# Index patterns and level masks of a fused RWKV and expert kernel, made at other places of the program

### What does this kernel compute?

```python
mod = (_silu(c) @ wmod).reshape(8, 6, 1, -1)          # sa, ca, ga, sb, cb, gb
h = _layernorm(x) * (1 + ca) + sa
x = x + ga * time_mix(h, ...)                         # S = w*S + k v^T ; y = r (S + u k v^T)
h = _layernorm(x) * (1 + cb) + sb
x = x + gb * experts(h, ...)                          # top-2 of 8, gelu(h w1 + b1) w2 + b2
```

### What was edited?

GpSimd makes the index patterns directly behind the identity, with a semaphore count of their own. VectorE converts the patterns and makes the masks of levels 0 and 1 ahead of the modulation; the masks of levels 2 to 6 and the pair product come behind tile 0's statistics. Where the masks were, only a wait for the last fills is left.

```diff
                             pattern=[[-1, P]], channel_multiplier=1).then_inc(S["consts"], 1)
+            g.iota(expert_i[:, :], [[1, E]], base=0, channel_multiplier=0)
+            g.iota(token_i[:, :], [[TOPK * TILE, TILES], [1, SUB]], base=0, channel_multiplier=TOPK * SUB)
+            g.iota(step_i[:, :], [[0, 1]], base=0, channel_multiplier=1)
+            g.iota(block_i[:, :], [[1, NBT]], base=0, channel_multiplier=0)
+            g.memset(cum[:, :, :], 0.0)
+            g.memset(begun[:, :], 0.0)
+            g.iota(place, [[0, H * SUB], [1, P // 2]], base=0, channel_multiplier=0).then_inc(S["consts"], 1)
 
             def rest_of_constants():
-                g.iota(expert_i[:, :], [[1, E]], base=0, channel_multiplier=0)
...
-                g.iota(place, [[0, H * SUB], [1, P // 2]], base=0, channel_multiplier=0)
                 g.memset(A[:, :, :, :, :], 0.0)
...
-                        act.wait_ge(S["consts"], 2)
+                        act.wait_ge(S["consts"], 3)
...
+            def patterns():
+                dve.wait_ge(S["consts"], 2)
+                v.tensor_copy(upper[:, :], upper_f[:, :])
...
+                v.tensor_scalar(step_block_f[:, :], step_block[:, :], 0.5, None, ALU.mult).then_inc(S["mask_step"], 1)
+                dve.wait_ge(S["mask_step"], 2)
+            def masks(levels):
+                for lv in levels:
+                    v.tensor_scalar(place_block(lv), place, lv, None, ALU.logical_shift_right).then_inc(S["mask_step"], 1)
+                    dve.wait_ge(S["mask_step"], 3 + lv)
+                    v.tensor_scalar(level_mask[:, lv, :], place_block(lv), step_block_f[:, lv:lv + 1], None, ALU.is_equal).then_inc(S["masks_ready"], 1)
+
+            def pair_product():
+                dve.wait_ge(S["masks_ready"], LEVELS)
+                v.tensor_copy(pair_mask[:, :], level_mask[:, 0, :]).then_inc(S["masks_ready"], 1)
+                dve.wait_ge(S["masks_ready"], LEVELS + 1)
+
+            patterns()
+            masks(range(2))
             dve.wait_ge(S["silu_in"], 1)
...
-            def make_masks():
-                dve.wait_ge(S["consts"], 2)
...
                     stats(SUB, x_row(e), stat1, mv1, "ln1", e)
+                    if isinstance(e, int) and e == 0:
+                        masks(range(2, LEVELS))
+                        pair_product()
...
                 if isinstance(n, int) and n == 0 and slot_no == 9:
-                    make_masks()
+                    dve.wait_ge(S["consts"], 3)
```

More of the change, by code:

```diff
@@ L454, in _ @@
                             pattern=[[-1, P]], channel_multiplier=1).then_inc(S["consts"], 1)
-            def rest_of_constants():
-                g.iota(expert_i[:, :], [[1, E]], base=0, channel_multiplier=0)
[L458 to L462, removed]
-                g.iota(place, [[0, H * SUB], [1, P // 2]], base=0, channel_multiplier=0)
+            g.iota(expert_i[:, :], [[1, E]], base=0, channel_multiplier=0)
[5 more added lines that the diff above has]
+            g.iota(place, [[0, H * SUB], [1, P // 2]], base=0, channel_multiplier=0).then_inc(S["consts"], 1)
+            def rest_of_constants():
                 g.memset(A[:, :, :, :, :], 0.0)
@@ L942, in _ @@
             v = nc.vector
+            def patterns():
+                dve.wait_ge(S["consts"], 2)
+                v.tensor_copy(upper[:, :], upper_f[:, :])
+                v.tensor_copy(ident_b[:, :], ident[:, :])
+                v.tensor_copy(expert_no[:, :], expert_i[:, :])
+                v.tensor_copy(token_no[:, :], token_i[:, :])
+                v.tensor_copy(block_no[:, :], block_i[:, :])
+                for lv in range(LEVELS):
+                    last = v.tensor_scalar(step_block[:, lv:lv + 1], step_i[:, :], lv, None, ALU.logical_shift_right)
+                last.then_inc(S["mask_step"], 1)
+                dve.wait_ge(S["mask_step"], 1)
+                v.tensor_scalar(step_block_f[:, :], step_block[:, :], 0.5, None, ALU.mult).then_inc(S["mask_step"], 1)
[11 more added lines that the diff above has]
+            masks(range(2))
             dve.wait_ge(S["silu_in"], 1)
```

### What did one profiled run look like?

One profiled execution on the slowest core, in us unless ns is written; L12 is line 12 of the kernel. 1 busy time (PEld: TensorE's weight loads), 2 busy tenths in 40 slices (PEclk: granted clock), 3 DMA queues, 4 the chain that ended last, 5 costly groups with the idle time before them and its releaser, 6 DMA issues. The chain is left out here.

```text
span 852.6 us, 18067 instructions
## 1 busy us (share of the span) xinstructions
PE 751.3 (88%) x4930; PEld 614.0 (72%) x4930; DVE 656.2 (77%) x2697; ACT 361.5 (42%) x845; POOL 521.1 (61%) x805
## 2 busy tenths in 40 slices
PE   2879898899898889889999967999999899999944
PEld 1546775786676577578668666999999789999821
DVE  1889899998998998997999976666565855555438
ACT  2432454356346345535534522664554344444400
POOL 5334557677677767766767664485775775555510
PEclk9999999999999999999999965999999999999969
DMA  4897000000000000000000005476777577777369
GB/s 140 293 422 292 1 2 22 15 24 21 13 23 17 16 19 17 24 12 20 23 10 26 18 10 169 144 227 226 235 236 230 180 232 234 231 224 223 132 217 376
DMA packets 42617, 106.47 MB, mean 125 GB/s; under 512 B 9399, under 2 KB 19475, under 8 KB 41520
## 3 DMA queue, kind: packets, MB, share of 16 engines
q1 hardware_dynamic: 31600, 84.42, 29.8%
q0 software_dynamic: 8640, 17.06, 5.7%
q10 hardware_dynamic: 2304, 4.20, 1.3%
HBM read 65.07 MB, written 41.49 MB: 125 GB/s over the span
## 5 line engine op out<-in xcount | busy, mean ns | idle before, releaser
L666 ACT ACTIVATE hid<-bank,wts 128x256 f32<-128x256 f32 x284 | 118.4, 471 | 142.0 <-PE bank L885 140.5
L542 POOL DMA_INDIRECT back<-yo,dest x142 | 141.4, 996 | 51.0 <-issue 48.3
L532 POOL DMA_INDIRECT sent<-pay,slot x128 | 133.1, 1040 | 35.4 <-issue 33.6
L772 PE MATMUL scores<-R,K 128*128 128x128 f32 x896 | 132.0, 293 | 13.5 <-DVE R L1063 12.6
L895 PEld LDWEIGHTS scores<-wts,hid 128*128 128x128 f32 x1136 | 137.8, 192 | 5.5 <-issue 1.4
L895 PE MATMUL scores<-wts,hid 128*128 128x128 f32 x1136 | 138.5, 275 | 1.2 <-DVE yo L1231 1.2
L772 PEld LDWEIGHTS scores<-R,K 128*128 128x128 f32 x896 | 118.3, 202 | 29.4 <-DVE R L1063 18.4
L885 PE MATMUL bank<-gotT,wts 128*128 128x256 f32 x568 | 135.8, 382 | 1.3 <-issue 1.3
L503 POOL TENSOR_TENSOR K<-K,total 128x256 f32<-128x256 f32 x96 | 73.6, 766 | 68.0 <-PE scores L772 67.6
L885 PEld LDWEIGHTS bank<-gotT,wts 128*128 128x128 f32 x568 | 103.4, 192 | 12.9 <-issue 1.5
L1063 DVE TENSOR_TENSOR R<-R,total 64x256 f32<-64x256 f32 x192 | 94.6, 493 | 12.1 <-PE scores L772 10.0
(11 more groups left out here) (260 smaller groups left out, 1495.9 us busy)
## 6 DMA issues: line engine op xcount, KB each, us to landing
wts<-in_ffn_w_dram SPq DMA_DIRECT2D x71, 578.0 KB, 3.9
sent<-hid SPq DMA_DIRECT2D x8, 1320.0 KB, 18.9
got<-sent SPq DMA_DIRECT2D x71, 132.0 KB
back<-hid SPq DMA_DIRECT2D x8, 1024.0 KB, 19.5
x_all<-in_attn_query_dram SPq DMA_DIRECT2D x16, 256.0 KB, 2.7
out_dram<-x_all ACTq DMA_DIRECT2D x16, 256.0 KB, 6.6
back<-yo,dest POOLq DMA_INDIRECT x142
sent<-pay,slot POOLq DMA_INDIRECT x128
```

What stands on the lines that cost most here:

```text
L532: g.indirect_dma_start(out=sent[:, :], out_offset=bass.IndirectOffsetOnAxis(ap=slot[:, q, k:k + 1], axis=0), in_=pay[:, q, k // TOPK, :], ...
L542: g.indirect_dma_start(out=back[:, :], out_offset=bass.IndirectOffsetOnAxis(ap=dest[:, i, j:j + 1], axis=0), in_=rows_out[:, i, j, :], in_ ...
L666: a.activation(hid[:, i % 2, f, 0:BLK], up_bank[i % 2][h][:, (f % 2) * BLK:(f % 2 + 1) * BLK], ACT.Gelu_apprx_tanh, bias=wts[:, i, B1_AT + ...
L772: last = m.matmul(scores[(lv + p) % 2][:, cs], K[:, p, cs], second, start=True, stop=True)
```

### How long did it take before?

| what | value |
|---|---|
| median of 3 runs | 857.07 us (851.34, 857.07, 857.74) |
| profiled execution, its own time | 854.33 us |
| profiled execution, span | 852.6 us |
| busy TensorE / VectorE / GpSimd / ScalarE | 751.3 / 656.2 / 521.1 / 361.5 us |
| instructions | 18,067 |

### What was predicted before the run?

Tile 0's start-up chain was taken as the limit: 1.1 us added early, 2.6 us saved on VectorE, only 0.4 us left at the second level's scores, giving 856.5 us, range 851.5 to 859 us.

### What happened to the run time?

New time over old: 1.0061, so slower.

| | before | changed |
|---|---|---|
| median of 20 runs | 855.84 us (849.23 to 858.26) | 860.36 us (853.29 to 866.12) |
| ratio to before, 95% interval | 1 | 1.0061 (1.0042 to 1.0080) |
| profiled execution, its own time | 854.33 us | 861.50 us |
| profiled execution, span | 852.6 us | 859.7 us |
| busy VectorE, instructions | 656.2 us, 2,697 | 662.8 us, 2,697 |

The kernel became slower by 0.61%, about 5 us. The ratio and its interval are of fast runs alone, so one slow run of the changed kernel (866.12 us) is not in them. VectorE executed the same number of instructions and was 6.6 us longer "busy" with them.

What follows compares the result with a forecast made beforehand.

Steps and rivals of the forecast that it cites:

- A gain of 0.4 us: At tile 0's second level's scores: of 2.6 us saved on VectorE, only 0.4 us was expected to be left.
- the other five masks: Masks of levels 2 to 6, moved into VectorE's gap behind tile 0's statistics, were expected to cost nothing.
- The 1.1 us ahead of the modulation: Patterns and two masks ahead of the modulation were to start it near 6.8 instead of 5.66 us, 1.1 us later.
- 36.6 us forecast: Start of tile 0's second level's scores, when TensorE would be free, against 36.98 us before.
- The sum itself: At the second level's scores: W 1.1 us later, R scaled near 35.5 us, TensorE free and scores starting near 36.6 us.
- the scaling of R: Ahead of the second level's scores: R was to be scaled 1.40 us after W, near 35.5 us.
- The way to slower that the prediction named: TensorE's later waits already hid the late masks, so the whole 1.1 us reaches the end: 858.2 us.
- The premise that a shift at the start is carried to the end: Everything follows tile 0's start-up chain, so a shift there reaches the program's end unless a wait takes it up.

### Why was the prediction wrong?

The prediction was 856.5 us and no measurable change; 860.36 us was measured, 0.61% slower than before, outside the range of 851.5 to 859 us. (A gain of 0.4 us on the 857.07 us of before would have been 856.7 us; the difference is without weight here.)

The step that failed was "the other five masks fall into VectorE's gap behind tile 0's statistics and should cost nothing". The gap was there on VectorE, 5.83 us long, and the block was known to take 4.84 us. But GpSimd was at work in the same gap: in the kernel before, its fills of A, R, state and the rows sent out ran from 13.72 to 21.71 us, behind tile 0's rstd (the reciprocal of its standard deviation) and the patterns. In their old place, from 26.78 us on, the masks came after the fills; in the new one they met them. The block took 11.8 us, and xx of tile 0, which stands behind it in VectorE's order, began at 23.51 us instead of 16.48 us. **That is the main cause: VectorE's mask operations were blocked by GpSimd's fills, each until the running fill ended.** With the fills held back until the masks were done, and all else as in the changed kernel, the block took 4.82 us and the kernel 854.73 us, a ratio to before of 0.9984 (0.9952 to 1.0016). With the fills only cut into pieces of at most 264 columns, still overlapping the masks, the block took 5.34 us and the kernel 855.25 us, ratio 1.0000 (0.9969 to 1.0032). Both intervals end below that of the changed kernel (1.0042 to 1.0080).

The trace of before held the warning in two places: GpSimd's fills of 1.80, 1.80, 1.16 and 2.29 us beside the gap, and three short operations of rstd on GpSimd, which took 0.20, 0.23 and 0.20 us alone and 0.22, 0.30 and 0.42 us beside the patterns and masks at their old place.

The 1.1 us ahead of the modulation was sized rightly (1.14 us measured), and that it would be taken up was right as well. With that part alone, and masks 2 to 6 at their old place, the second level's scores of tile 0 began at 35.85 us, against 36.98 us before and 36.6 us forecast, and the kernel took 851.91 us, ratio 0.9959 (0.9922 to 0.9995). TensorE was free earlier than forecast mainly because it had lost only 0.55 us by the first scores (32.16 against 31.61 us). Its pairs of 512-column products shortened from 1.9 to 1.0 us at about the same moment in both traces, between 26 and 28 us, so that in the delayed kernel fewer of them were long; what made them shorter wasn't tried (the granted clock stands at 1.00 in both).

The sum itself is tested best by the kernel with the fills held back, which has the planned order without the collision: there the second level's scores began at 36.26 us, 0.72 us earlier than before, where 0.4 us were forecast. One term was too small: the scaling of R took 1.87 us and not 1.40 us; GpSimd had begun its product of K and W 0.01 us ahead of it. It cost nothing, since R was done at 35.85 us, before TensorE was free. The gain didn't last, for a reason that the prediction doesn't have: from tile 1's first product to the fifth level's scores of tile 0 the mean granted clock was 0.63 in that kernel, where it was 1.00 before, and the fifth level's scores came 0.56 us later than before. That its 854.73 us lie near the forecast time doesn't bear out the forecast gain of 0.4 us: that gain is smaller than the scatter of the runs, and the trace shows a gain of 0.72 us and a loss of 1.28 us in its place.

The way to slower that the prediction named, 858.2 us by a delay of 1.1 us that is carried on, was not what happened: that delay was in the kernel with the fills held back too, and cost nothing measurable. The premise that a shift at the start is carried to the end held roughly for the large delay: 7.03 us at xx were 5.26 us at the second level's scores, 6.10 us at tile 2 and 4.92 us at the last tile, while the median rose by 4.5 us. It did not hold for the small gains: the 1.13 us won with the early part alone had become a delay of 0.29 us by the fifth level's scores (48.35 against 48.06 us).

### What carries over to other kernels?

A gap on one engine isn't free for an operation that shares something with another engine: before VectorE's work is moved into a gap, look at what GpSimd executes in that stretch, and for how long each of its instructions runs. Fills without a consumer near can wait until the short work is through (here by one semaphore), or be cut into pieces, so that a waiting engine gets its turn soon. In a trace, an operation of one shape that takes 0.42 us in one place and 2.61 us in another is not doing more work; compare its end with the ends on the other engines. And time won at one wait has to be followed past it: here 1.2 to 1.4 us were lost again within 13 us, when TensorE was granted a lower clock.

### What did the runs show of the hardware that was not expected?

A blocked VectorE operation counts as busy and names no releaser; only its length (0.42 or 0.49 us alone, up to 2.61 us blocked) and its end, 0.27 or 0.28 us behind the fill's end, tell. The fills were stretched in turn in the changed kernel: R's took 2.08 us instead of 1.80 us and state's 1.44 us instead of 1.16 us. The Trainium skill, page "SBUF — State Buffer", section "Who interferes with whom", says that VectorE and GpSimd share one pair of ports, which a `tensor_scalar` of VectorE can take in a two-port mode, and that whoever is first keeps it for the whole instruction while the other fully blocks. The traces agree for the length of the blocking: in the changed kernel VectorE ended 0.27 or 0.28 us behind each fill, and with pieces of at most 264 columns no mask operation took over 0.61 us. In which mode they ran is in no trace.

Not every operation of VectorE is hit. In the kernel before, xx of tile 0, a difference of two SBUF operands in `tensor_tensor` form, started at 16.48 us and took 0.69 us, while GpSimd was filling R (15.46 to 17.26 us); tile 1's, with no fill near, took 0.68 us at 43.16 us. The same section states that an operation of VectorE with two SBUF inputs contends with a GpSimd instruction that reads SBUF, and not with one that only writes it. The trace agrees, as a fill only writes. The other half is in the traces too. VectorE's scaling of R by W and GpSimd's product of K and W, each with two SBUF inputs, start within 0.01 us of each other. In the kernel before VectorE was first: its two operations took 1.40 us and GpSimd's 1.11 us. In the changed kernel GpSimd was first (39.95 against 39.96 us): its operation took 0.84 us and VectorE's two 1.87 us.
